# A gated recurrence with a shared expert at its side: units in partitions, a proposal split by ScalarE, turn and logits in one product

## The chip, the cores and the metric

One core of a Trainium2 chip runs the kernel. The metric is the device time of one execution in microseconds (us); less is better. Matrix products run on TensorE (PE, its weight loads PEld), elementwise work on VectorE (DVE), activations on ScalarE (ACT), small integer work and indirect DMAs on GpSimd (POOL), and most DMAs are issued by SyncE (SP).

## The reference

Two layers over x, seen by the kernel as 128 steps of a batch of 32 with 128 features, 4096 tokens in all. Layer 0 is a GRU and, on its output, a mixture of experts; layer 1 is a tanh recurrence and a quantised MLP. The change lies in layer 0, whose step is (prop is true at every fourth step):

```python
def step(h, inp):
    x_t, prop = inp
    z = sigmoid([x_t, h] @ Wz + bz);  r = sigmoid([x_t, h] @ Wr + br)
    h_cand = tanh([x_t, r * h] @ Wh + bh)
    h_new = (1 - z) * h + z * h_cand
    h_next = where(prop, tanh(h_new @ Wp + bp), h_new)
    return h_next, h_new
a, g = split(h @ Ws1 + bs1);  ys = (a * gelu(g)) @ Ws2 + bs2   # shared expert
logits = (h @ Wr + br) / 1.5            # 12 experts, the two highest are taken
x = x + ys + (the two experts' outputs, weighted by a softmax of two)
```

## The kernel before

The kernel has three stages. The first runs the GRU over the steps and does the shared expert and the router beside it; the second runs 75 tiles of tokens through the 12 experts; the third is layer 1. Only the first stage and its two ends are touched.

**A quad.** Four steps of the recurrence are a quad (`gru_quad`, one on each of PE, ACT and DVE, called for quads 0 to 31; the middle ones in a hardware loop). The state is held with features in partitions and the batch of 32 in columns. Operands are split into a high and a low float16 part, so a gate is three products of 32 columns. A step s goes round the engines:
- PE adds the products of the new part of the state (`g_e_p`) to the gates r and z, high parts first, then the low ones (L648, called from `gru_quad`).
- ACT takes tanh of r (L1010), then of z (L1012).
- DVE makes the high part of r*h (L1244), the full one (L1245) and the low part (L1247), then the same three of the kept state (L1250 to L1254).
- PE adds the candidate's three products; ACT takes its tanh (L1014); DVE makes the high, full and low part of the new share (L1259 to L1262) and the state h2 (L1267); meanwhile PE adds the kept share, then the new one for the next step.
- After step 3 PE adds the products of the proposal instead, ACT takes its tanh with a bias column (L1025), DVE doubles it into a high part, a full one and a low one (L1234, L1235, L1237), and the next quad's PE adds wait for these.

**Side work.** An order written out by hand puts the other work of PE into the gaps of a quad. A step has two gaps: gap 1 between the gates' adds and the candidate's, gap 2 between the candidate's adds and those for the next step; the boundary is what stands between the proposal's adds and the next quad's. A float32 product is two MATMULs in the trace, a float32 transposition one. The side work is: the input's three gate products of the next quad with their bias (`x_part`: L636, L640), four products of the shared expert's first layer of the quad before (`shared_up`, L658; tokens in partitions, bias of 256 columns in two MATMULs through `add`), the turn of its activation by PE (L761, L762) with a copy by ACT (L1044), two products of its second layer (`shared_down`, through `add`) with biases (L772), the logits (L665, L666) and the turn of h (L662) at the boundary, and the ranks of the router (L768, L769). ACT copies h to `h_tok` (L1035), splits a piece of an expert's weights (L1030) and takes the Gelu (L1040); DVE does the router (L1289 to L1298), the product with the Gelu (L1304), the sum with the residual (L1309), `place` (L1313) and its share of the weights (L1282).

**POOL** turns the router's choice into rows and sends the tokens of a quad with two indirect DMAs (`experts_of`, `rows_of` L542 to L556, `send` L563), in the order rows of quad j, experts of quad j+1, send of quad j. The second stage begins when the last send has landed.

**SP's queue** at the start: weights and inputs, then three moves of the split biases (L416) for which PE waits, then the loads of expert weights (L419) and the rest.

Of the kernel before, what the change touches and what calls it, by code (L numbers as in the profile page):

```python
# [20 lines left out]
F16 = mybir.dt.float16  # L21
# [6 lines left out]
P = 128  # L28
# [5 lines left out]
E = 12  # L34
# [21 lines left out]
BX_AT, RB_AT = N_BIAS, N_BIAS + P  # L56
ROWS = BIAS_ROWS + 2
# [11 lines left out]
def build(nc, x_t, x_tok, h0_t, gru_w, gru_wp, gru_bp, we1, we2, ws1, ws2, wr, bias,  # L69
          rnn_wx, rnn_wh, rnn_b, w1_t, w2_t, ln1_w, ln1_b, b1, ln2_w, ln2_b, b2, out):  # L70
    with ExitStack() as ctx:
# [12 lines left out]
        ident = sb("ident", [P, P])  # L84
# [13 lines left out]
        w_prod = sb("w_prod", [P, 2, P], F16)  # L98
        scale_row = sb("scale_row", [P, P], BF16)
        wp_sb = sb("wp_sb", [P, P])  # L100
        bp_sb = sb("bp_sb", [P, 1])
# [7 lines left out]
        wr_sb = sb("wr_sb", [P, E])  # L109
# [49 lines left out]
        s_at = sb("s_at", [P, HS])  # L159
# [70 lines left out]
        sq_out = sb("sq_out", [P, D])  # L230
# [58 lines left out]
        hT_done = sem("hT_done")  # L289
        h_tok_ready = sem("h_tok_ready")  # L290
        lg_done = sem("lg_done")
# [5 lines left out]
        sT_done = sem("sT_done")  # L297
        s_at_ready = sem("s_at_ready")
# [6 lines left out]
        rank_done = sem("rank_done")  # L305
# [53 lines left out]
        ROUTER_STEPS = 3  # L359
# [13 lines left out]
        rank_at = D  # L373
        count_at, wsum_at = 2 * E, 3 * E
# [24 lines left out]
        def _(sp):  # L399
# [6 lines left out]
            sp.dma_start(bp_sb[:, :], gru_bp).then_inc(gru_in, 16)  # L406
# [4 lines left out]
            sp.dma_start(wr_sb[:, :], wr).then_inc(ffn_in, 16)  # L411
# [3 lines left out]
            for part in range(3):  # L415
                sp.dma_start(bias3[part:part + 1, :].rearrange("a (r n) -> a r n", n=P),  # L416
                             bias_p[:, part, :]).then_inc(bias_moved, 16)
            def load_weights(c):
                sp.dma_start(w_stage[c % 2][:, 0:W_CHUNK], we1[:, c * W_CHUNK:(c + 1) * W_CHUNK])\  # L419
                  .then_inc(w1_in[c % 2], 16)  # L420
# [72 lines left out]
        def _(pool):  # L493
# [16 lines left out]
            pool.wait_ge(gru_in, 16 * 4)  # L510
# [12 lines left out]
            pool.wait_ge(ffn_in, 16 * 3)  # L523
            pool.tensor_scalar(ws1_sb[:, :], ws1_sb[:, :], 0.5, None, ALU.mult).then_inc(w_scaled, 1)
            pool.tensor_scalar(wr_sb[:, :], wr_sb[:, :], 0.5, None, ALU.mult).then_inc(w_scaled, 1)
# [3 lines left out]
            def experts_of(j):  # L529
# [6 lines left out]
                pool.tensor_tensor(any_q[:, :], hot_q[:, 0, :], hot_q[:, 1, :], ALU.add).then_inc(any_ready, 1)  # L536

# [81 lines left out]
        def _(pe):  # L619
            pe.wait_ge(consts, 11)  # L620
            pe.wait_ge(gru_in, 16 * 4)
            pe.wait_ge(w_scaled, 1)
            pe.wait_ge(w_split, 7)
            pe.wait_ge(bias_moved, 48)
# [29 lines left out]

            def shared_up(p, part):

                at = slice(part * HS // 2, (part + 1) * HS // 2)
                return pe.matmul(a_ps[:, at], h2[p][:, :, :], ws1_sb[:, at], start=(part == 0), stop=False,  # L658
                                 skip_group_check=True)

            def turn_h(p):
                pe.transpose(t_ps[:, 0:P], h2[p][:, :, :], ident[:, :]).then_inc(hT_done, 1)  # L662

            def logits(p):
                pe.matmul(l_ps[:, 0:E], h2[p][:, :, :], wr_sb[:, :], start=True, stop=False)  # L665
                pe.matmul(l_ps[:, 0:E], ones_b[:, :], bias3[:, BR_AT:BR_AT + E], start=False,  # L666
                          stop=True).then_inc(lg_done, 1)

            def shared_bias(half):
                add(a_ps[:, half * HS:(half + 1) * HS], ones_b[:, :],  # L670
                    bias3[:, BS1_AT + half * HS:BS1_AT + (half + 1) * HS])

            def gru_quad(k, p, last=False):
# [3 lines left out]
                for s in range(QUAD):  # L677
# [3 lines left out]
                    if s == 0:  # L681
                        pe.wait_ge(hp_ready, 3 * q + 1)
                        add_high(r_at, w_new, 1, h_prev_p)
                        add_high(z_at, w_new, 0, h_prev_p)
                        pe.wait_ge(hp_ready, 3 * q + 3)
                        add(r_at, w_new[:, 0, 1, :], h_prev_p[:, 1, :]).then_inc(r_gate, 1)
                        add(z_at, w_new[:, 0, 0, :], h_prev_p[:, 1, :]).then_inc(z_gate, 1)
# [7 lines left out]

# [989 lines left out]
```

## Time and profile before

| | us |
|---|---|
| median of 3 runs | 754.98 (753.16 to 755.35) |
| the profiled execution, its own time | 755.83 |
| its span, first to last instruction | 754.0 |
| start to the first activation of the recurrence | 15.77 |
| quads 0 to 30 | 318.52 |
| quad 31 and what follows until the first expert tile reaches PE | 24.86 |
| experts and layer 1 | 394.85 |

The span is what the rows of the trace cover; 1.8 us of the execution's time lie around it. In the rows below a time is counted from the first instruction. A row of a timeline gives start, duration, engine (a q marks its queue), line, operation, what is written from what, shapes, how many in a row are merged (x2: two of the same tile and line with no idle time between), and in brackets the idle time of the engine before it with what ended it. PEclk is the granted TensorE clock as a share of 2.4 GHz: 0.50 is the lower level, 1.2 GHz, and 1.00 the higher.

### The profile page before, as it was taken

What the parts mean: (1) busy time and instruction counts of PE and PEld (TensorE: products, weight loads), DVE (VectorE), ACT (ScalarE), POOL (GpSimd) and SP (SyncE); (2) the same over time, 40 slices, a digit from 0 to 9 for tenths busy, and PEclk for the clock granted to TensorE, in tenths of its full rate; (3) what the DMA queues carried; (4) which work ended last, traced back from release to release, by engine and by line L of the source; (5) the groups of instructions that cost most, each with busy time, mean ns of one, the idle gap of its engine ahead of it and who ended that gap; (6) DMA issues with size and microseconds to landing.
All of it is one profiled execution on the core that took longest, in us unless ns stands there. A gap on an engine that the chain in (4) does not pass through costs nothing.

```text
span 754.0 us, 20195 instructions
## 1 busy us (share of the span) xinstructions
PE 651.8 (86%) x5163; PEld 522.4 (69%) x5168; DVE 505.6 (67%) x2364; ACT 328.1 (44%) x1219; POOL 246.0 (33%) x525
## 2 busy tenths in 40 slices
PE   2889999999999999994899999999947788988862
PEld 1668888777777777773677777777736577876741
DVE  4687777887777887888544444444421488899885
ACT  1333333333333333331344444444422478888874
POOL 4044343444343444445000000000025666665221
PEclk9985555566666666665899999999985557578655
DMA  6700000000000000002111111111112112211001
GB/s 220 298 25 23 30 30 30 30 22 23 30 30 30 30 22 23 30 26 64 43 53 51 50 52 49 49 52 52 51 34 60 43 46 57 56 56 53 28 15 29
DMA packets 42682, 37.44 MB, mean 50 GB/s; under 512 B 7233, under 2 KB 39200, under 8 KB 42272
## 3 DMA queue, kind: packets, MB, share of 16 engines
q1 hardware_dynamic: 37692, 28.36, 12.1%
q0 software_dynamic: 4096, 8.40, 3.6%
q10 hardware_dynamic: 868, 0.39, 0.2%
q8 instruction: 10, 0.16, 0.1%
q14 instruction: 16, 0.13, 0.1%
HBM read 22.90 MB, written 12.06 MB: 46 GB/s over the span
## 4 chain that ended last, share of the span: by engine, by line
PE 56%; DVE 17%; issue 10%; ACT 7%; POOL 5%; DMA 4%; DVEq 1%; SPq 0%; ACTq 0%; POOLq 0%
PE bank L648 12%; PE bank L861 10%; PE bank L871 7%; PE bank L846 4%; PE bank L636 4%; PE bank L864 3%; POOL we_sb L581 3%; PE bank L658 3%; PE bank L945 2%; DVE g_rh L1245 2%; DVE g_rh_p L1247 2%; PE bank L665 2%; PE bank L912 2%; ACT g_r L1010 2%; DVE g_e_p L1259 1%
## 5 line engine op out<-in xcount | busy, mean ns | idle before, releaser
L581 POOL DMA_INDIRECT we_sb<-slots_out,slot x64 | 66.3, 1036 | 228.5 <-DMA slots_out<-e_y 204.2
L861 PE MATMUL bank<-we_sb,xg_t 128*128 x450 | 98.6, 329 | 0.0
L658 PE MATMUL bank<-ws_sb,h 128*128 128x128 f32 x256 | 96.1, 480 | 0.0
L1072 ACT ACTIVATE e_at<-bank 128x384 f32<-128x384 f32 x75 | 36.8, 490 | 103.5 <-PE bank L846 103.5
L945 PEld LDWEIGHTS bank<-r_t,rwh_sb 128*128 128x128 f32 x254 | 61.9, 286 | 28.4 <-ACT r_t L1158 22.8
L945 PE MATMUL bank<-r_t,rwh_sb 128*128 128x32 f32 x254 | 64.0, 342 | 12.2 <-ACT r_t L1158 11.6
L563 POOL DMA_INDIRECT slots_in<-h_tok,sent x64 | 66.0, 1031 | 26.0 <-issue 25.5
L1014 ACT ACTIVATE g_c<-bank 128x32 f32<-128x32 f32 x128 | 25.2, 197 | 105.8 <-PE bank L648 105.8
L636 PE MATMUL bank<-xt_sb,gx 128*128 (+1 forms) x192 | 57.7, 396 | 12.1 <-DMA bias<-bias_p 12.1
L648 PEld LDWEIGHTS bank<-g_rh_p,w_prod 128*128 128x128 f16 x384 | 35.9, 114 | 45.6 <-DVE g_rh_p L1244 13.9
L1010 ACT ACTIVATE g_r<-bank 128x32 f32<-128x32 f32 x128 | 25.2, 197 | 96.1 <-PE bank L648 96.1
L871 PEld LDWEIGHTS bank<-we_sb,e_at 128*128 128x128 f32 x450 | 59.9, 191 | 6.5 <-issue 1.8
L1424 DVE TENSOR_TENSOR xg_t<-bank,xg_t 128x128 f16<-128x128 f32 x75 | 21.8, 291 | 63.1 <-ACT xg_t L1064 63.1
L658 PEld LDWEIGHTS bank<-ws_sb,h 128*128 128x128 f32 x256 | 63.9, 310 | 0.1
L1436 DVE SCALAR_TENSOR_TENSOR e_act<-bank,e_gl 128x384 f32<-128x384 f32 x75 | 41.8, 557 | 32.9 <-PE bank L864 32.9
L871 PE MATMUL bank<-we_sb,e_at 128*128 x450 | 62.5, 275 | 1.3 <-ACT e_at L1072 1.3
L648 PE MATMUL bank<-g_rh_p,w_prod 128*128 128x32 f16 x384 | 50.2, 199 | 14.9 <-DVE g_rh L1245 5.2
L861 PEld LDWEIGHTS bank<-we_sb,xg_t 128*128 128x128 f16 x450 | 42.9, 98 | 20.7 <-issue 0.7
L648 PE MATMUL bank<-g_e_p,w_new 128*128 128x32 f16 x669 | 50.7, 188 | 3.8
L636 PEld LDWEIGHTS bank<-xt_sb,gx 128*128 128x128 f32 x192 | 42.0, 270 | 11.9 <-issue 11.8
L648 PEld LDWEIGHTS bank<-g_na_p,w_kept 128*128 128x128 f16 x669 | 41.0, 113 | 13.3 <-ACT g_c L1014 5.0
L542 POOL TENSOR_TENSOR pick<-hot_q,where_q 128x24 f32<-128x24 f32 x32 | 7.5, 235 | 128.8 <-DVE where_q L1313 128.8
(216 smaller groups left out, 1712.4 us busy)
## 6 DMA issues: line engine op xcount, KB each, us to landing
xg<-slots_in SPq DMA_DIRECT2D x75, 64.0 KB, 1.8
slots_out<-e_y SPq DMA_DIRECT2D x75, 64.0 KB, 1.6
e_gl<-in_we SPq DMA_DIRECT2D x32, 144.0 KB, 2.1
we_sb<-in_we SPq DMA_DIRECT2D x1, 2304.0 KB, 17.9
res<-in_x_tok SPq DMA_DIRECT2D x1, 2048.0 KB, 12.5
res<-x SPq DMA_DIRECT2D x16, 128.0 KB
out<-o_sb SPq DMA_DIRECT2D x32, 64.0 KB, 1.7
xt_sb<-in_x_t SPq DMA_DIRECT2D x1, 1792.0 KB, 8.0
```

Source lines behind the costliest of these rows:

```text
L563: pool.indirect_dma_start(out=slots_in, out_offset=bass.IndirectOffsetOnAxis(ap=sent[:, k, j:j + 1], axis=0), in_=h_tok[:, j, :], in_offse ...
L581: pool.indirect_dma_start(out=y_got[:, k, 2 * m + p, :], out_offset=None, in_=slots_out, in_offset=bass.IndirectOffsetOnAxis(ap=slot[:, k, ...
L636: pe.matmul(gate_input(p, g), gx[:, g, :], xt_sb[:, ds(q * P, P)], start=(g != 2), stop=False, skip_group_check=True)
L648: return pe.matmul(dst, w, v, start=False, stop=False, skip_group_check=True)
L658: return pe.matmul(a_ps[:, at], h2[p][:, :, :], ws1_sb[:, at], start=(part == 0), stop=False, skip_group_check=True)
L846: mm = pe.transpose(et_ps[:, c * P:(c + 1) * P], e_act[p][:, c * P:(c + 1) * P], ident[:, :])
L861: pe.matmul(ps[p][:, 0:HR], xg_t[p][:, x_part, :], we1_p[:, ds(e * (2 * HR) + (at + w_part * W_LO), HR)], start=(x_part == 0 and w_part == ...
L871: pe.matmul(ey_ps[p][:, 0:D], e_at[p][:, c * P:(c + 1) * P], we2_sb[:, ds(e * HR + c * D, D)], start=(c == 0), stop=False)
L945: pe.matmul(rx_ps[p][:, s * BATCH:(s + 1) * BATCH], rwh_sb[:, :], prev, start=False, stop=False, skip_group_check=True).then_inc(r_done, 1)
L1010: act.activation(g_r[:, :], r_ps[p][:, z_cols(s)], ACT.Tanh, scale=0.5 / W_SCALE).then_inc(r_tanhed, 1)
L1072: act.activation(e_at[p][:, :], et_ps[:, 0:HR], ACT.Copy).then_inc(e_at_ready, 1)
L1436: dve.scalar_tensor_tensor(e_act[p][:, :], ea_ps[p][:, 0:HR], 1.0 / W_SCALE, e_gl[p][:, :], ALU.mult, ALU.mult).then_inc(e_act_ready, 1)
```

## The change

- **Shared expert.** Its first layer now has the weights stationary and the tokens moving, so units lie in partitions: no turn of the activation, no copy by ACT, and the bias is a column that ACT's Gelu (two of 128x128 for one of 128x256) and DVE's product (two for one) take with them.
- **Proposal.** Its bias is a product of 32 columns on PE (`prop_bias`). ACT takes the tanh twice, first straight into the high float16 part, then in float32; DVE makes the low part from these. The doubled weights that this needs for step 0 are kept (`w_first`).
- **Turn and logits.** One float32 product with 140 columns, the identity beside the router's weights (`head`), into one bank; the router's bias is added by DVE.
- **Side work, one per gap.** Step 0: one bias and half of `shared_down`, then the other half. Steps 1 and 2: one `shared_up` in each gap. Step 3: `ranks` and `x_part` 1, then `x_part` 0. Boundary: `x_part` 2, `prop_bias`, `head`. The bias of x is moved into that of the second layer.
- **DVE, ACT, POOL.** The high part of the kept state goes ahead of the low part of r*h. The router is spread over steps 0 and 1, `place` and the product with the Gelu go to step 3, ACT's split of weights to step 0 and DVE's to step 2. POOL copies the router's choice for later. `place` of the quad before is now in the same quad.
- **Start.** One DMA fewer and five more on SP ahead of the moves of the biases, one more on ACT, and three small moves more for which PE waits.

The diff, cut to its core:

```diff
+            sp.dma_start(head_w[:, P:P + E], wr).then_inc(ffn_in, 16)
+            sp.dma_start(br_row[:, :], bias[...].to_broadcast([P, E])).then_inc(ffn_in, 16)
+            for c in range(4):
+                sp.dma_start(bs1_col[:, c:c + 1], bias[...].rearrange("r n -> n r"))...
             for part in range(3):
                 sp.dma_start(bias3[part:part + 1, :]..., bias_p[:, part, :]).then_inc(bias_moved, 16)
+                sp.dma_start(bias3[3 + part:4 + part, BS2_AT:BS2_AT + P], ...).then_inc(bias_moved, 16)
# POOL, experts_of
                 pool.tensor_tensor(any_q[:, :], hot_q[:, 0, :], hot_q[:, 1, :], ALU.add)...
+                pool.tensor_copy(top_v[:, j, :], top[j % 2][:, 0:2]).then_inc(top_kept, 1)
+                pool.tensor_copy(top_i[:, j, :], tix[j % 2][:, 0:2]).then_inc(top_kept, 1)
# PE
+            def prop_bias(p):
+                add(zc_ps[p][:, prop_cols], bias3[:, BP_AT:BP_AT + P], scale_row[:, 0:BATCH])
             def shared_up(p, part):
-                return pe.matmul(a_ps[:, at], h2[p][:, :, :], ws1_sb[:, at], ...)
+                return pe.matmul(a_ps[:, part * P:(part + 1) * P], ws1_sb[:, part * P:(part + 1) * P], h2[p][:, :, :], ...)
+            def head(p):
+                pe.matmul(t_ps[:, 0:P + E], h2[p][:, :, :], head_w[:, :], start=True, stop=True).then_inc(head_done, 1)
                     if s == 0:
-                        pe.wait_ge(hp_ready, 3 * q + 1)
-                        add_high(r_at, w_new, 1, h_prev_p)
+                        pe.wait_ge(hp_hi, q + 1)
+                        add_high(r_at, w_first, 1, h_prev_p)
...
                     if s == 0 and valid(q - 2):
-                        shared_down(q - 2)
+                        pe.wait_ge(rank_ready, q - 1)
+                        down_bias()
+                        shared_down(q - 2, 0)
                     if s == 1 and side:
-                        shared_up(o, 1)
-                        shared_bias(0)
+                        shared_up(o, 0)
                     if s == 2 and side:
-                        shared_up(o, 3).then_inc(sh_done, 1)
-                    if s == 2 and valid(q + 1):
-                        x_bias(o, 1)
+                        shared_up(o, 2)
+                    if s == 3 and side:
+                        if valid(q - 2):
+                            pe.wait_ge(rank_ready, q - 1)
+                        ranks(q - 1)
                     if s == 3 and valid(q + 1):
-                        x_part(q + 1, o, 2)
+                        x_part(q + 1, o, 1)
...
-                    if s == 0 and side:
-                        shared_up(o, 0)
-                    if s == 0 and valid(q + 1):
-                        x_product(q + 1, o, 1)
+                    if s == 0 and valid(q - 2):
+                        shared_down(q - 2, 1)
                     if s == 1 and side:
-                        shared_up(o, 2)
-                        shared_bias(1)
-                    if s == 2 and valid(q + 1):
+                        shared_up(o, 1)
+                    if s == 2 and side:
+                        shared_up(o, 3).then_inc(sh_done, 1)
+                    if s == 3 and valid(q + 1):
                         x_part(q + 1, o, 0)
-                    if s == 3 and side:
-                        ranks(q - 1)
-                        down_bias()
-                        shared_turn(q - 1)
...
-                        logits(p)
-                        turn_h(p)
+                        x_part(q + 1, o, 2)
+                        prop_bias(o)
+                        turn_h(q, p)
...
+            def turn_h(q, p):
+                    pe.wait_ge(lg_read, q)
+                pe.wait_ge(h_ready, 4 * q + 4)
+                head(p)
# ACT
                     act.activation(g_z[:, :], ...)
+                    if s == 0 and side:
+                        keep_h(q - 1)
                     act.activation(g_c[:, :], ...)
-                    if s == 0 and side:
-                        keep_h(q - 1)
-                    if s == 1:
+                    if s == 0:
                         weights_high(k, p)
                     if s == 2 and side:
                         shared_gelu(q - 1)
-                    if s == 3 and side:
-                        shared_copy(q - 1)
-                    act.activation(h_prev[:, :], zc_ps[p][:, prop_cols], ACT.Tanh, scale=1.0 / W_SCALE,
-                                   bias=bp_sb[:, :]).then_inc(prop_tanh, 1)
+                    act.activation(h_prev_p[:, 0, :], zc_ps[p][:, prop_cols], ACT.Tanh, ...).then_inc(hp_hi, 1)
+                    act.activation(h_prev[:, :], zc_ps[p][:, prop_cols], ACT.Tanh, ...).then_inc(prop_tanh, 1)
...
-                act.activation(s_gl[:, :], a_ps[:, HS:2 * HS], ACT.Gelu).then_inc(s_gelu, 1)
+                for c in range(2):
+                    act.activation(s_gl[:, c * P:(c + 1) * P], a_ps[:, (2 + c) * P:(3 + c) * P], ACT.Gelu,
+                                   bias=bs1_col[:, 2 + c:3 + c]).then_inc(s_gelu, 1)
# DVE
-                        dve.tensor_scalar(h_prev_p[:, 0, :], h_prev[:, :], 2.0, None, ALU.mult)...
+                        dve.tensor_tensor(h_prev_p[:, 1, :], h_prev[:, :], h_prev_p[:, 0, :], ALU.subtract)...
                         dve.tensor_scalar(h_prev2[:, :], h_prev[:, :], 2.0, None, ALU.mult).then_inc(hp_ready, 1)
-                        dve.tensor_tensor(h_prev_p[:, 1, :], h_prev2[:, :], h_prev_p[:, 0, :], ALU.subtract)...
...
+                    if s == 0 and side:
+                        dve.wait_ge(h_tok_ready, q)
+                        router_logits(q - 1, 1 - p)
...
+                    if s == 0 and side:
+                        router_top(q - 1, 1 - p)
...
+                    if s == 1 and side:
+                        router_index(q - 1, 1 - p)
-                    if s == 2 and side:
-                        shared_act(q - 1)
-                    if s == 3:
+                    if s == 2:
                         weights_low(q, p)
+                    if s == 3 and side:
+                        place(q - 1)
+                        shared_act(q - 1)
```

## Rows read from the trace of the kernel before

**Rows 1.** Sums by stretch: busy times with counts, PEclk, DMA share, GB/s.

```profile
15.77:25.29 9.52, 7.05 (x73) 5.34 (x73) 6.68 (x44) 2.55 (x15) 0.00 (x0) 1.00 1.00 420
25.29:334.29 309.00, 293.21 (x2787) 238.22 (x2788) 244.74 (x1618) 103.76 (x511) 126.15 (x351) 0.64 0.11 35
334.29:359.15 24.86, 13.06 (x101) 10.38 (x101) 19.76 (x92) 4.36 (x20) 12.54 (x32) 0.57 0.17 52
```

**Rows 2.** Timeline of ACT, quad 9.

```profile
108.75 0.20 ACT L1010 ACTIVATE g_r<-bank 128x32 f32<-128x32 f32 x1 [0.92 <-PE bank L648]
108.84 0.19 ACT L1012 ACTIVATE g_z<-bank 128x32 f32<-128x32 f32 x1
...
111.23 0.20 ACT L1010 ACTIVATE g_r<-bank 128x32 f32<-128x32 f32 x1 [0.96 <-PE bank L648]
...
115.74 0.20 ACT L1010 ACTIVATE g_r<-bank 128x32 f32<-128x32 f32 x1 [0.58 <-PE bank L648]
...
117.84 0.29 ACT L1025 ACTIVATE h_prev<-bank,bp_sb 128x32 f32<-128x32 f32 x1
119.05 0.20 ACT L1010 ACTIVATE g_r<-bank 128x32 f32<-128x32 f32 x1 [0.92 <-PE bank L648]
```

**Rows 3.** Timeline of ACT, quad 0, which has no side work of a quad before.

```profile
17.87 0.20 ACT L1010 ACTIVATE g_r<-bank 128x32 f32<-128x32 f32 x1 [0.85 <-PE bank L648]
...
19.97 0.20 ACT L1010 ACTIVATE g_r<-bank 128x32 f32<-128x32 f32 x1 [0.52 <-PE bank L648]
```

**Rows 4.** Timeline of ACT, step 0 of quad 28.

```profile
303.90 0.20 ACT L1010 ACTIVATE g_r<-bank 128x32 f32<-128x32 f32 x1 [0.90 <-PE bank L648]
...
305.99 0.20 ACT L1010 ACTIVATE g_r<-bank 128x32 f32<-128x32 f32 x1 [0.66 <-PE bank L648]
```

**Rows 5.** Sums by stretch, columns as in group 1: quad 9, and step 0 of quad 28.

```profile
108.75:119.05 10.30, 10.12 (x94) 8.58 (x95) 8.11 (x54) 3.32 (x18) 4.33 (x12) 0.50 0.08 27
303.90:305.60 1.70, 1.59 (x21) 1.36 (x21) 1.28 (x9) 0.68 (x4) 0.00 (x0) 0.99 0.31 87
```

**Rows 6.** Timeline of PE, step 3 of quad 9, gap 1 and its end.

```profile
115.57 0.78 PE L636 MATMUL bank<-xt_sb,gx 128*128 x2
116.14 0.32 PE L640 MATMUL bank<-scale_row,bias 128*128 128x128 bf16 x1
116.24 0.51 PE L648 MATMUL bank<-g_rh_p,w_prod 128*128 128x32 f16 x3
```

**Rows 7.** Timeline of PE, a product in step 0 of quad 28.

```profile
304.75 0.47 PE L658 MATMUL bank<-ws_sb,h 128*128 128x128 f32 x2
```

**Rows 8.** Timelines of PE and DVE, boundary of quads 9 and 10.

```profile
117.59 0.21 PE L648 MATMUL bank<-g_e_p,w_new 128*128 128x32 f16 x1
...
118.25 0.18 DVE L1234 TENSOR_SCALAR h_prev_p<-h_prev 128x32 f16<-128x32 f32 x1 [0.20 <-ACT h_prev L1025]
...
118.55 0.19 DVE L1237 TENSOR_TENSOR h_prev_p<-h_prev,h_prev_p 128x32 f16<-128x32 f32 x1
```

**Rows 9.** Timeline of ACT, quad 1, the first Gelu.

```profile
31.20 1.28 ACT L1040 ACT_TABLE_LOAD   x1
32.49 0.38 ACT L1040 ACTIVATE s_gl<-bank 128x256 f32<-128x256 f32 x1
```

**Rows 10.** Timelines of SP's queue and PE at the start.

```profile
7.12 2.37 SPq L416 DMA_DIRECT2D bias<-bias_p  x3
9.54 0.46 SPq L419 DMA_DIRECT2D e_gl<-in_we  x1
...
12.11 0.77 PE L636 MATMUL bank<-xt_sb,gx 128*128 128x128 f32 x2 [12.11 <-DMA bias<-bias_p]
```

**Rows 11.** Timelines of ACT, DVE, POOL at the end of the stage.

```profile
341.11 0.20 ACT L1010 ACTIVATE g_r<-bank 128x32 f32<-128x32 f32 x1 [0.57 <-PE bank L648]
...
345.23 0.23 POOL L542 TENSOR_TENSOR pick<-hot_q,where_q 128x24 f32<-128x24 f32 x1 [2.44 <-DVE where_q L1313]
...
353.60 1.02 POOL L563 DMA_INDIRECT slots_in<-h_tok,sent  x1 [0.50 <-POOL sent L556]
```

More of the change, by code:

```diff
@@ L653, in add_high @@
                 add(dst, w[:, 1, g, :], v[:, 0, :])
+            def prop_bias(p):
+                add(zc_ps[p][:, prop_cols], bias3[:, BP_AT:BP_AT + P], scale_row[:, 0:BATCH])
             def shared_up(p, part):
[L657 to L671, printed above, removed]
+                return pe.matmul(a_ps[:, part * P:(part + 1) * P], ws1_sb[:, part * P:(part + 1) * P], h2[p][:, :, :],
+                                 start=(part == 0), stop=False, skip_group_check=True)
+            def head(p):
+                pe.matmul(t_ps[:, 0:P + E], h2[p][:, :, :], head_w[:, :], start=True, stop=True).then_inc(head_done, 1)
             def gru_quad(k, p, last=False):
@@ L792, in _ @@
             o = 1
-            pe.wait_ge(h_ready, 4 * QUADS)
-            pe.wait_ge(lg_read, QUADS - 1)
-            logits(o)
-            shared_down(QUADS - 2)
-            turn_h(o)
-            pe.wait_ge(s_act_ready, QUADS - 1)
-            shared_up(o, 0)
-            shared_bias(0)
-            shared_bias(1)
-            for part in range(1, 4):
+            turn_h(QUADS - 1, o)
+            pe.wait_ge(rank_ready, QUADS - 1)
+            down_bias()
+            shared_down(QUADS - 2, 0)
+            shared_down(QUADS - 2, 1)
+            for part in range(4):
                 mm = shared_up(o, part)
@@ L1020, in gru_quad @@
                         shared_gelu(q - 1)
-                    if s == 3 and side:
-                        shared_copy(q - 1)
                 if not last:
                     act.wait_ge(prop_done, q + 1)
-                    act.activation(h_prev[:, :], zc_ps[p][:, prop_cols], ACT.Tanh, scale=1.0 / W_SCALE,
-                                   bias=bp_sb[:, :]).then_inc(prop_tanh, 1)
+                    act.activation(h_prev_p[:, 0, :], zc_ps[p][:, prop_cols], ACT.Tanh, scale=1.0 / W_SCALE)\
+                       .then_inc(hp_hi, 1)
+                    act.activation(h_prev[:, :], zc_ps[p][:, prop_cols], ACT.Tanh, scale=1.0 / W_SCALE)\
+                       .then_inc(prop_tanh, 1)
             def weights_high(k, p):
@@ L1059, in _ @@
             act.wait_ge(gap_ready, 1)
-            act.activation(th[:, :], v_gap[:, :], ACT.Tanh, scale=0.5).then_inc(th_ready, 1)
+            act.activation(th[:, :], v_gap[:, :], ACT.Tanh, scale=0.5 / TAU).then_inc(th_ready, 1)
             def copy_in(i, p):
@@ L1254, in gru_quad @@
                     dve.tensor_tensor(g_na_p[:, 1, :], g_na[:, :], g_na_p[:, 0, :], ALU.subtract).then_inc(na_ready, 1)
-                    if s == 1 and side:
-                        router(q - 1, 1 - p, 0)
+                    if s == 0 and side:
+                        dve.wait_ge(h_tok_ready, q)
+                        router_logits(q - 1, 1 - p)
                     dve.wait_ge(c_tanh, t + 1)
@@ L1323, in _ @@
                 gru_quad(k, 1)
+            router_logits(QUADS - 1, 1)
+            router_top(QUADS - 1, 1)
+            router_index(QUADS - 1, 1)
             add_shared(QUADS - 2)
-            place()
-            router(QUADS - 1, 1, 0)
-            router(QUADS - 1, 1, 1)
             dve.wait_ge(l1_in, 16 * 10)
@@ L1332, in _ @@
             shared_act(QUADS - 1)
[L1333 to L1334 removed]
             dve.wait_ge(count_done, 1)
+            place(QUADS - 1)
             count = l_ps[:, count_at:count_at + E]
```

184 lines of the change are left out of this document (88 added, 96 removed).

## The prediction

> **What bounds the kernel now.** I first cut the span into stretches. The recurrence's quads 1 to 30 take 309.00 us, 10.30 each; quad 0 takes 9.52; from quad 31 to the first expert tile it is 24.86 [rows 1]. The change touches nothing behind that tile, so its 394.85 us stand. PE is busy 95% of the 309 us, but a busy PE in a chain of short waits says little. So I read the chain instead: from one tanh of r (g_r) to the next. In quad 9 step 0 takes 2.48, steps 1 and 2 together 4.51, step 3 up to the proposal's tanh 2.10, and from there to the next quad's g_r 1.21 [rows 2]: 10.30. In quad 0, with nothing of an earlier quad beside it, a step takes 2.10 [rows 3]. That is the chain alone, PE to ACT to DVE to PE to ACT to DVE. So .38 in step 0 and .31 in steps 1 and 2 are side work that reaches into the chain, .69 a quad, and step 3 has none.
>
> Is it PE's side work? Quad 9 ran at a granted clock of .50, the 1.2 GHz level; step 0 of quad 28, with the same side work, ran at .99, the 2.4 GHz level [rows 5], and took 2.09 [rows 4]. So in step 0 it is PE time: four float32 products in two gaps. In steps 1 and 2 part of it is DVE's router, which the change spreads out as well.
>
> **Prices at 1.2 GHz.** A float32 product holds PE .57 until the next group, a 128-column bf16 bias .10 [rows 6], so 32 columns cost .03. At 2.4 GHz the pair of MATMULs takes .47 where it takes .78 at the lower level [rows 6, 7]: .31 less.
>
> **Steps 0 to 3.** Each gap now holds one product, .57; gap 1 of step 0 adds a bias, .67; step 3 holds the ranks and .67 (two MATMULs of 12 columns, under .03 each), then .67. Do these fit? Step 3 of quad 9 has x_part, .67, in its gap 1, and in gap 2 the ranks, two biases and two transpositions, and took 2.10, the chain alone [rows 2, 6]. No gap of the new order within a step holds over .05 more than this. So I take 2.10 for all four steps: .69 less than in quad 9. The bounds are 0 and .05 more for each of eight gaps, .4 a quad at the worst. On DVE the product with the Gelu and place move into the slack of step 3, and weights_low from step 3 to step 2; beside them the chain's DVE work of a step has not changed, as the high part of the kept state only changes places with a wait. Moving ACT's split of weights (cover: half a step without a tanh) I cost at nothing; without that cover it would be .4.
>
> ACT has one new collision. The last shared_up is now in gap 2 of step 2, so the Gelu can start only some .4 before the next g_r, and it is two operations with a bias column. The 256-wide one took .38 [rows 9]; a bias column made a 32-wide tanh .29 instead of .20 [rows 2]. If that .09 holds ACT only in its latency the pair passes in time; if it holds the engine both times, g_r is some .1 late. I take .05, bounds 0 and .11. Removed with it: ACT's copy of the turned activation, which lay beside other work.
>
> **The boundary.** Here the change pulls both ways. The chain: before, DVE started .41 after the proposal's tanh and its low part .30 later, and g_r came .50 after that [rows 2, 8]. Now ACT writes the high part itself, its second tanh starts .09 later (as g_z follows g_r [rows 2]), lasts .20 without a bias, and DVE makes the low part at once, .12 after its end as now: .09 + .20 + .12 + .50 = .91 instead of 1.21, so .30 less. But in front of the adds of the new quad PE now has, where logits and the turn were hidden: x_part .67, prop_bias .03, head .57 and .02 for its 12 more columns. From the last proposal MATMUL at 117.59 the tanh comes at .25 [rows 2, 8]. The block ends at .02 + .67 + .03 + .59 = 1.31 after that MATMUL; four high adds and the low one follow, .15, and g_r .25 behind the last: 1.71. Less .25, this is 1.46 from tanh to g_r, against 1.21 before. So at the lower clock ACT's split buys nothing and the boundary costs .25 more. The bounds are .91, PE out of the way, and 1.6.
>
> **A quad at 1.2 GHz:** 4 x 2.10 + 1.46 + .05 = 9.91 against 10.30, .39 less. Thirty quads give -11.7. The first Gelu loads its table, 1.28 [rows 9]; it now does so behind the late shared_up and not right after the tanh, so up to 1.28 more falls on the chain: +1.2. Quad 0 has no side work to lose and gets the block: 4 x 2.10 + 1.46 = 9.86 for 9.52, +.3. The first three steps of quad 31, 6.82 from 334.29 to 341.11 [rows 1, 11], become 6.35: -.5.
>
> **The start.** PE starts at 12.11, when the biases' moves have landed [rows 10]. SP issues four more loads ahead of them, at .46 each as its ordinary ones [rows 10]; these end about when the split biases are ready, as SP stood idle for them. Then three small moves lie between the large ones: they add at most 3 x .46 = 1.4 and at least the two ahead of the last large one if a short one issues in half of that, .5. I take +.9.
>
> **The tail.** The last send starts at 353.60, 12.5 after the last step's g_r, and POOL leads to it without a pause from 345.23, when place of quad 30 releases it, 4.1 after that g_r [rows 11]. Place now stands behind h2 of the last step, some 2.0 after g_r; POOL starts 2.1 earlier and has two copies more, about .2 each: -1.6. Nearest other end: 0, if the last head or the ranks come late, as the four shared_up stand before them.
>
> **Sum:** -11.7 + 1.2 + .3 - .5 + .9 - 1.6 = -11.4. The execution profiled took 755.83, .85 above the median of the runs, so on the median's scale 754.98 - 11.4 = 743.6; I say 744.
>
> **The rivals.**
> 1. *The boundary runs at the higher clock* (.06). Both float32 products of the block cost .31 less, 1.46 becomes .84, and the chain's .91 holds: a quad is 9.31, thirty save .6 more each, 18 in all: 726. For: 309 us have a mean clock of .64, so the higher level is granted in part of each later quad. Against: in quad 9 it was not granted at all with PE busy 98% [rows 5], and the change takes work off PE: per quad two bias MATMULs of 256 columns, two transpositions and one of h. By the Trainium skill (TensorE: Matmul & The Clock Gate, Part 1: The HAM clock gate) the clock is low by default and activity releases it; a block without a pause at the boundary could do so. By that rule the time would be this rival's; the trace agrees with it only in part, as quad 9 shows.
> 2. *The gaps were not what stretched the steps* (.04). Then steps stay at 2.48 and 2.25, only the boundary changes: 30 x .25 + .9 + .3 + 1.2 - 1.6 = +8, 763. Quad 28 speaks against it.
> 3. *ACT reloads its table* (.03), the case for slower: the Gelu with a bias in step 2, two of them, would make ACT load a table of 1.28 [rows 9] in each quad on the way to g_r of step 3. Thirty times 1.28 is 38: 782. It decides from .38 a quad on. Against: between quads 1 and 30 Tanh, copy and Gelu already alternate after one load.
> 4. *The gaps overrun a little everywhere* (.1): up to .3 a quad, 744 to 753; the change then does most of what it says.
>
> My own case has .77, with 736 to 749 around it from the bounds of ACT, start, tail and boundary.
>
> **How the numbers follow.** The time is that of my case, 744. The range must leave out no more than 2 in 10 and reaches to the milder half of rivals 1 and 4: 732 to 751. A measurement of this kernel tells about .3% from nothing, 2.3 us: faster means under 752.7. My case, rival 1 and nearly all of rival 4 lie there: .91. Rivals 2 and 3 are slower: .05 with a little of each taken off for a half effect. The same: .04.
>
> **What the new profile would show.** Right: g_r to g_r of 2.10 in steps 0 to 2 at .50 clock; 1.4 to 1.5 from the first proposal tanh to g_r, with PE busy throughout and head its last group; PE's first product near 13; the last send 11 after the last step's g_r; two table loads in the stage. Wrong: a boundary near .9 at the lower clock (then PE's block does not hold it), steps over 2.2, or a stretch 25 to 334 whose clock is near 1.00.

## The result, and the profile after

The changed kernel takes 749.36 us in the median of four runs (748.84 to 750.08), the one before 754.97 (753.16 to 755.35): a ratio of 0.9938, with an interval of 0.9924 to 0.9952. It is 5.6 us faster where 11 were forecast. The profiled execution took 750.08 with a span of 748.1, 5.9 less than the span before.

Sums by stretch of the kernel after, cut at the same events as [rows 1] (columns: length, busy time with count of PE, PEld, DVE, ACT, POOL, PEclk, DMA share, GB/s):

```profile
0.00:16.36 16.36, 2.34 (x16) 2.08 (x17) 7.18 (x20) 1.29 (x2) 8.43 (x26) 1.00 0.53 154
16.36:26.37 10.01, 7.14 (x72) 5.36 (x72) 6.27 (x43) 2.54 (x15) 0.00 (x0) 1.00 1.01 430
26.37:331.18 304.81, 295.00 (x2607) 247.00 (x2607) 226.40 (x1589) 99.78 (x541) 133.03 (x418) 1.00 0.12 36
331.18:354.60 23.42, 11.47 (x90) 9.33 (x89) 19.32 (x91) 4.08 (x20) 12.60 (x30) 0.82 0.19 57
354.60:748.10 393.50, 336.10 (x2193) 264.42 (x2193) 227.43 (x591) 216.17 (x673) 99.08 (x116) 0.81 0.16 46
```

Quads 1 to 30 went from 309.00 to 304.81, where 298.5 had been forecast; nearly the whole miss is in this row. A warning on its clock of 1.00: the first change of the clock that this trace records is at 342.9, so ahead of that the figure rests on no record. The durations tell the level: a float32 pair takes .77 in the fence on the boundary below, as the .78 at 1.2 GHz in [rows 6] and not the .47 at 2.4 GHz in [rows 7]. In the experiment that moves the second Gelu, whose quads are otherwise built alike, the trace does record the clock there: .50 from 162 to 352.

Timeline of ACT in the kernel after, quad 9 and the start of quad 10, answering [rows 2]:

```profile
108.25 0.20 ACT L1003 ACTIVATE g_r<-bank 128x32 f32<-128x32 f32 x1 [1.25 <-PE bank L657]
...
110.45 0.20 ACT L1003 ACTIVATE g_r<-bank 128x32 f32<-128x32 f32 x1 [0.51 <-PE bank L657]
...
113.61 0.20 ACT L1009 ACTIVATE g_c<-bank 128x32 f32<-128x32 f32 x1 [0.77 <-PE bank L657]
114.23 0.63 ACT L1035 ACTIVATE s_gl<-bank,bs_col 128x128 f32<-128x128 f32 x2 [0.42 <-PE bank L669]
114.74 0.20 ACT L1003 ACTIVATE g_r<-bank 128x32 f32<-128x32 f32 x1
...
116.85 0.20 ACT L1017 ACTIVATE h_prev_p<-bank 128x32 f16<-128x32 f32 x1 [0.85 <-PE bank L657]
116.94 0.19 ACT L1019 ACTIVATE h_prev<-bank 128x32 f32<-128x32 f32 x1
...
118.38 0.20 ACT L1003 ACTIVATE g_r<-bank 128x32 f32<-128x32 f32 x1 [1.25 <-PE bank L657]
```

Step 0 takes 2.20, steps 1 and 2 together 4.29, step 3 to the proposal's tanh 2.11, and from there to g_r 1.53: 10.13. The forecast was 9.91. The .22 are .10 in step 0, .08 in step 2 (of which .05 had been taken) and .07 at the boundary. For each the profile suggests a cause, which the experiments then test.

*Step 0.* Timeline of DVE in the kernel after, the first product of step 0 and of step 1:

```profile
108.58 0.19 DVE L1238 SCALAR_TENSOR_TENSOR g_rh_p<-g_r,h_prev 128x32 f16<-128x32 f32 x1 [1.10 <-ACT g_r L1003]
...
110.68 0.19 DVE L1238 SCALAR_TENSOR_TENSOR g_rh_p<-g_r,h 128x32 f16<-128x32 f32 x1
```

The same product starts .33 after g_r in step 0 and .23 after it in step 1. It has two waits in the source: for g_r, and behind it for the doubled state (hp_ready; `h_prev` in the row), which was written 1.1 us earlier.

*Step 2.* The two Gelus hold ACT from 114.23; g_r of step 3 follows at 114.74 with no idle time ahead of it. It comes 1.13 after g_c, where 1.05 is usual.

*The boundary.* Timelines of PE and DVE in the kernel after, between quads 9 and 10, answering [rows 8]:

```profile
116.40 0.41 PE L657 MATMUL bank<-g_e_p,w_new 128*128 128x32 f16 x3
...
116.65 0.77 PE L645 MATMUL bank<-xt_sb,gx 128*128 x2
...
117.22 0.31 PE L649 MATMUL bank<-scale_row,bias 128*128 128x128 bf16 x1
...
117.32 0.23 PE L657 MATMUL bank<-scale_row,bias 128*128 128x32 bf16 x1
...
117.33 0.19 DVE L1228 TENSOR_TENSOR h_prev_p<-h_prev,h_prev_p 128x32 f16<-128x32 f32 x1
117.39 0.82 PE L673 MATMUL bank<-head_w,h 128*128 128x140 f32 x2
...
118.00 0.37 PE L657 MATMUL bank<-h_prev_p,w_first 128*128 128x32 f16 x6
```

ACT's high part is written by 117.05 and DVE's low part by 117.52, and the adds that want them start at 118.00. PE has no pause: x_part .67, prop_bias .07, head .61. So PE's block sets the boundary, as forecast; the boundary is .07 longer than forecast, most of it because prop_bias costs .07 and not .03, and the block starts .03 later.

### The profile page after: what moved, and what is told of

It is laid out like the page before. It is cut to its first block, busy times and chain, and to the rows that moved or that the text cites. A ratio compares the mean times of both kernels' runs of the same rounds, so it can differ in the third digit from the quotient of the medians.

```text
span 748.1 us, 19906 instructions
## 1 busy us (share of the span) xinstructions
PE 652.0 (87%) x4975; PEld 528.2 (71%) x4976; DVE 486.6 (65%) x2334; ACT 323.9 (43%) x1250; POOL 253.1 (34%) x589
## 4 chain that ended last, share of the span: by engine, by line
PE 62%; DVE 13%; issue 8%; POOL 7%; ACT 5%; DMA 3%; SPq 1%; DVEq 1%; POOLq 0%; ACTq 0%
PE bank L657 14%; PE bank L852 10%; PE bank L645 8%; PE bank L862 7%; PE bank L669 5%; POOL we_sb L590 4%; PE bank L837 4%; PE bank L855 3%; PE bank L673 3%; ACT g_r L1003 3%; DVE g_rh_p L1238 2%; DVE g_rh L1239 2%; DMA we_sb<-slots_out,slot 2%; DVE xt_sb L1564 2%; POOL rsq L614 2%
## 5 line engine op out<-in xcount | busy, mean ns | idle before, releaser
L669 PE MATMUL bank<-h,ws_sb 128*128 128x128 f32 x256 | 97.8, 488 | 0.0
L645 PE MATMUL bank<-xt_sb,gx 128*128 (+1 forms) x192 | 74.6, 493 | 12.7 <-DMA bias<-bias_p 12.7
L936 PEld LDWEIGHTS bank<-r_t,rwh_sb 128*128 128x128 f32 x254 | 60.2, 279 | 30.1 <-ACT r_t L1151 25.0
L540 POOL TENSOR_SCALAR hot_q<-iota_e,tix 128x12 f32<-128x12 f32 x64 | 20.3, 324 | 148.5 <-DVE tix L1295 148.5
L657 PE MATMUL bank<-g_rh_p,w_prod 128*128 128x32 f16 x384 | 55.6, 202 | 13.5 <-DVE g_rh L1239 5.1
L657 PEld LDWEIGHTS bank<-g_rh_p,w_prod 128*128 128x128 f16 x384 | 33.6, 113 | 46.5 <-DVE g_rh_p L1244 16.7
L669 PEld LDWEIGHTS bank<-h,ws_sb 128*128 128x128 f32 x256 | 65.5, 317 | 0.0
L645 PEld LDWEIGHTS bank<-xt_sb,gx 128*128 128x128 f32 x192 | 49.7, 319 | 12.9 <-issue 12.3
L657 PE MATMUL bank<-g_e_p,w_new 128*128 128x32 f16 x669 | 57.8, 192 | 0.2
L855 PE MATMUL bank<-bias,scale_row 128*128 x150 | 49.4, 329 | 0.0
## 6 DMA issues: line engine op xcount, KB each, us to landing
res<-in_x_tok SPq DMA_DIRECT2D x1, 2048.0 KB, 11.7
```

The source lines that it names most:

```text
L645: pe.matmul(gate_input(p, g), gx[:, g, :], xt_sb[:, ds(q * P, P)], start=(g != 2), stop=False, skip_group_check=True)
L657: return pe.matmul(dst, w, v, start=False, stop=False, skip_group_check=True)
L669: return pe.matmul(a_ps[:, part * P:(part + 1) * P], ws1_sb[:, part * P:(part + 1) * P], h2[p][:, :, :], start=(part == 0), stop=False, sk ...
L855: mm = pe.matmul(ps[p][:, 0:HR], scale_row[:, :], bias3[:, ds(e * (2 * HR) + (B1_AT + at), HR)], start=False, stop=True)
L936: pe.matmul(rx_ps[p][:, s * BATCH:(s + 1) * BATCH], rwh_sb[:, :], prev, start=False, stop=False, skip_group_check=True).then_inc(r_done, 1)
```

## The experiments

All eleven start from the changed kernel unless said otherwise. Times are medians, ratios are to the kernel before with their 95% interval; that kernel's own median, taken beside them, was 755.37 (the wait, the light boundary, no split, the split alone), 754.30 (both Gelu runs, biases early, all three) and 755.15 (one bias between, and the last two). "Boundary" is the time from the first proposal tanh to g_r in quad 9.

**The wait in step 0.** The fulfilled wait goes first.

```diff
+                    if s == 0:
+                        dve.wait_ge(hp_ready, 2 * q + 2)
                     dve.wait_ge(r_tanhed, t + 1)
                     if s > 0:
                         dve.wait_ge(h_ready, t)
-                    else:
-                        dve.wait_ge(hp_ready, 2 * q + 2)
```

> The changed kernel, with one thing altered: on DVE, ahead of the high part of r*h of step 0, the wait for the doubled state comes before the wait for the tanh of r, not behind it. My theory: in the changed kernel a wait that is long fulfilled stands behind the one that counts and starts that product 0.33 us after g_r instead of 0.23. Then step 0 falls from 2.20 to 2.10, 31 quads save 0.105 each, 3.3 us: 746. Rival, the side work in gap 1 of step 0 (bias and half of the second layer) holds the candidate's adds: then step 0 stays at 2.20 and the time at 749.4.

Measured 746.82, 0.9883 [0.9861, 0.9906]. Timelines of ACT and DVE of this kernel in step 0 of quad 9, whose g_r is at 107.57:

```profile
107.80 0.19 DVE L1238 SCALAR_TENSOR_TENSOR g_rh_p<-g_r,h_prev 128x32 f16<-128x32 f32 x1 [1.00 <-ACT g_r L1003]
...
109.67 0.20 ACT L1003 ACTIVATE g_r<-bank 128x32 f32<-128x32 f32 x1 [0.51 <-PE bank L657]
```

The product starts .23 after g_r and step 0 takes 2.10; steps 1 to 3 and the boundary stayed as they were. So the order of the two waits costs .105 a quad in quads 2 to 31, which are built by the hardware loop. In quads 0 and 1, which stand outside the loop, it is the other way round. Timelines of ACT and DVE at the start of quad 1, the changed kernel first and then this one:

```profile
26.37 0.20 ACT L1003 ACTIVATE g_r<-bank 128x32 f32<-128x32 f32 x1 [1.31 <-PE bank L657]
26.60 0.19 DVE L1238 SCALAR_TENSOR_TENSOR g_rh_p<-g_r,h_prev 128x32 f16<-128x32 f32 x1 [1.05 <-ACT g_r L1003]
...
26.46 0.20 ACT L1003 ACTIVATE g_r<-bank 128x32 f32<-128x32 f32 x1 [1.31 <-PE bank L657]
26.76 0.19 DVE L1238 SCALAR_TENSOR_TENSOR g_rh_p<-g_r,h_prev 128x32 f16<-128x32 f32 x1 [1.12 <-ACT g_r L1003]
```

There the changed kernel's order gives .23 and the swapped one .30. Steps 1 to 3 have the late wait first too, with h_ready behind it, and start .23 after g_r everywhere. So it is not the order in the source by itself. The trace of the changed kernel has an instruction of DVE's sequencer, FUSED_REGOPS of L1237 (the line of the second wait), between g_r and the product, .10 ahead of the latter. It stands there in step 0 of the 30 quads of the loop and in none of the other places; with the swap it is gone. That this instruction is what costs the .105 is read from the trace and not shown by a run of its own.

**The Gelus.** One kernel puts the second Gelu into step 3 (`shared_gelu` called with half 0 in step 2 and half 1 in step 3), the other leaves out the Gelu's bias column.

```diff
                     if s == 2 and side:
-                        shared_gelu(q - 1)
+                        shared_gelu(q - 1, 0)
+                    if s == 3 and side:
+                        shared_gelu(q - 1, 1)
```

> The changed kernel with its second Gelu moved from step 2 to step 3, behind the candidate's tanh. Theory, the pair holds ACT when g_r of step 3 is due: step 2 falls from 2.18 to 2.10, 31 quads save 0.08 each, 2.5 us: 747; in quad 1 the table load stays. Rival, DVE's share of the weights in step 2 is what holds step 3: then step 2 stays at 2.18 and the time at 749.4.

```diff
                     act.activation(..., ACT.Gelu,
-                                   bias=bs1_col[:, 2 + c:3 + c]).then_inc(s_gelu, 1)
+                                   ).then_inc(s_gelu, 1)
```

> The changed kernel with the bias left out of both Gelus (they take no bias column; the gate half of the shared expert lacks its bias). Theory, the bias column holds ACT 0.09 longer each time: the second Gelu starts 0.18 instead of 0.27 behind the first, both end in time, step 2 falls to 2.10, 2.5 us less: 747. Rival, it is that there are two Gelus and that they start late: then they keep their 0.27 and step 2 stays at 2.18.

Measured 747.51, 0.9903 [0.9876, 0.9930], and 747.41, 0.9916 [0.9887, 0.9944]. Timeline of ACT without the bias:

```profile
112.84 0.20 ACT L1009 ACTIVATE g_c<-bank 128x32 f32<-128x32 f32 x1 [0.77 <-PE bank L657]
113.46 0.45 ACT L1035 ACTIVATE s_gl<-bank 128x128 f32<-128x128 f32 x2 [0.42 <-PE bank L669]
113.89 0.20 ACT L1003 ACTIVATE g_r<-bank 128x32 f32<-128x32 f32 x1
```

The pair takes .45 instead of .63 and g_r is 1.05 after g_c. The second Gelu starts .18 after the first where with the bias it starts .27 after it. So the bias column holds ACT .09 longer; it is not latency alone. The Trainium skill (ScalarE: Activation LUTs, What ACT_TABLE_LOAD costs) puts a pointer operand at some 93 ns and lets ACTIVATEs overlap by as much; the .18 between the two pairs agrees.

**The boundary's block.** x_part 2 is left out.

```diff
-                        x_part(q + 1, o, 2)
                         prop_bias(o)
                         turn_h(q, p)
```

> The changed kernel without the third gate product of the input and its bias at the boundary (x_part 2, 0.67 us of PE at 1.2 GHz); the candidate lacks its input part, nothing else is left out. Theory, PE's block sets the boundary: from the proposal's first tanh to g_r it falls from 1.53 until DVE's low part sets it, which starts 0.48 after that tanh and is followed by g_r 0.50 later: 0.98. That is 0.55 a quad, 17 us: 732. Rival, the two tanhs and DVE behind them set it: it stays at 1.5 and the time near 749. If the granted clock rises where PE has less to do, the steps 0 to 2 would change too; I expect no change.

Measured 731.45, 0.9677 [0.9655, 0.9699]; boundary .97, steps as before. So PE's block held the boundary of the changed kernel. Timelines of ACT, DVE and PE without x_part 2:

```profile
111.77 0.20 ACT L1016 ACTIVATE h_prev_p<-bank 128x32 f16<-128x32 f32 x1 [0.85 <-PE bank L657]
...
112.25 0.19 DVE L1227 TENSOR_TENSOR h_prev_p<-h_prev,h_prev_p 128x32 f16<-128x32 f32 x1
112.32 0.42 PE L657 MATMUL bank<-h_prev_p,w_first 128*128 128x32 f16 x6
112.75 0.20 ACT L1002 ACTIVATE g_r<-bank 128x32 f32<-128x32 f32 x1 [0.69 <-PE bank L657]
```

PE's adds begin .55 after the tanh instead of 1.15, .60 earlier, but g_r comes only .56 earlier. The six adds take .42 where they took .37, as the low ones now wait for DVE's low part, which is written at 112.44. So here the chain through the two tanhs and DVE ends last: .48 to the low part and .50 from there, the .98 expected. It is .97 and not the .91 of the forecast, because DVE starts .19 after the second tanh's end and not .12.

**No split.** ACT writes the tanh once; DVE makes both parts again, high part first. The proposal's bias stays on PE.

```diff
-                    act.activation(h_prev_p[:, 0, :], zc_ps[p][:, prop_cols], ACT.Tanh, ...).then_inc(hp_hi, 1)
...
-                        dve.wait_ge(hp_hi, q + 1)
...
+                            dve.tensor_copy(h_prev_p[:, 0, :], h_prev[:, :]).then_inc(hp_hi, 1)
```

> The changed kernel with ACT's split undone: one tanh at the boundary, DVE makes the high, the doubled and the low part as in the kernel before. Theory, PE's block hides the split at the boundary: DVE's low part would start some 0.3 later, g_r could come at 1.2 to 1.3 by the chain, PE allows it only at 1.53, so nothing changes: 749.4 within 1. Rival, the split is what makes the boundary as short as it is: then 0.3 a quad longer, 759.

Measured 749.76, 0.9927 [0.9904, 0.9950], boundary 1.53: no change. In this kernel as it stands ACT's split buys nothing.

**The split alone, in the kernel before,** with the bias column on both tanhs. For room, `y_sum` and `sq_out` share memory with `s_at` and `s_gl`.

```diff
+                    act.activation(h_prev_p[:, 0, :], ..., ACT.Tanh, ..., bias=bp_sb[:, :]).then_inc(hp_hi, 1)
                     act.activation(h_prev[:, :], ..., ACT.Tanh, ..., bias=bp_sb[:, :]).then_inc(prop_tanh, 1)
...
-                        dve.tensor_scalar(h_prev_p[:, 0, :], h_prev[:, :], 2.0, None, ALU.mult)...
```

> The kernel before with ACT's split alone: two tanhs at the proposal, both with the bias column, DVE makes the low part from them; the doubled weights for step 0 are added. PE's logits and turn end 0.54 after the tanh. If a bias column holds ACT (two Gelus with one started 0.27 apart in the changed kernel), the second tanh starts 0.18 behind the first, ends 0.29 later, and with 0.19 until DVE and 0.50 until g_r the boundary takes 1.16 instead of 1.21: 1.5 us less in all, 753.5. Rival, the bias costs only latency: 1.07 and 4.3 us less, 750.7. Second rival, the split gains its whole 0.3 a quad: 746.

Measured 754.07, 0.9980 [0.9969, 0.9992]; boundary 1.16 where it was 1.21, as expected. With a bias column on both, the second tanh starts .19 after the first and lasts .28, which takes back most of what the split gives.

**The biases early.** The three biases of x open their banks in gap 1 of steps 1 and 2, prop_bias goes with the last, and only the products stay where x_part was.

```diff
                     if s == 1 and valid(q + 1):
+                        x_bias(o, 1)
+                        x_bias(o, 0)
...
                     if s == 2 and valid(q + 1):
+                        x_bias(o, 2)
+                        prop_bias(o)
...
-                        x_part(q + 1, o, 2)
-                        prop_bias(o)
+                        x_product(q + 1, o, 2)
                         turn_h(q, p)
```

> The changed kernel with the biases of the next quad's gates and of its proposal moved out of step 3 and the boundary into gap 1 of steps 1 (two of 128 columns) and 2 (one of 128 and the proposal's 32). Theory, PE's block sets the boundary and gap 1 has some 0.25 us idle: from tanh to g_r 1.53 becomes 1.35 (0.107 and 0.072 less), the steps stay as they are, 31 quads save 0.18 each, 5.6 us: 744. Rival, the gaps have no room: steps 1 and 2 grow by 0.1 to 0.2 each and the time stays at 749 or is above.

Measured 739.83, 0.9808 [0.9781, 0.9834]; boundary 1.21 to 1.22 where 1.35 was expected. Timeline of PE there:

```profile
113.66 0.78 PE L645 MATMUL bank<-xt_sb,gx 128*128 x2
114.23 0.68 PE L669 MATMUL bank<-head_w,h 128*128 128x140 f32 x2
114.69 0.37 PE L653 MATMUL bank<-h_prev_p,w_first 128*128 128x32 f16 x6
```

x_product still holds PE .57, but head .46 instead of .61. Either it is its neighbour, a float32 product directly ahead of it, or something else that moved with the biases. So:

**One bias between.** As the last, but prop_bias stands between x_product and head.

```diff
                         x_product(q + 1, o, 2)
+                        prop_bias(o)
                         turn_h(q, p)
```

> e7 with the proposal's bias product of 32 columns put back between the input's product and head at the boundary. In e7 the boundary fell by 0.32, where the biases' own time is 0.18. Theory: the rest, 0.14, is that head's first MATMUL directly follows another float32 one, and then takes 0.23 until the second instead of 0.375. Then this small bias costs 0.072 of its own and 0.14 for the break: boundary 1.43, 31 quads, 6.6 us over e7: 746.5. Rival, the 0.14 came from elsewhere: only 0.07 more, 1.29, 742.

Measured 746.16, 0.9884 [0.9860, 0.9909]. Timeline of PE:

```profile
115.62 0.78 PE L645 MATMUL bank<-xt_sb,gx 128*128 x2
116.18 0.23 PE L653 MATMUL bank<-scale_row,bias 128*128 128x32 bf16 x1
116.25 0.82 PE L669 MATMUL bank<-head_w,h 128*128 128x140 f32 x2
116.86 0.37 PE L653 MATMUL bank<-h_prev_p,w_first 128*128 128x32 f16 x6
```

The boundary is 1.43: .07 for the bias itself and .15 for head, which takes .61 again. A 32-column bias costs 6.3 us over the run by where it stands, about three times what its own time explains (.07 in 31 quads, 2.2 us).

**All three:** the wait first, the Gelus apart, the biases early.

> The changed kernel with all three at once: the wait of step 0 in the other order, the second Gelu in step 3, the biases in gap 1 of steps 1 and 2. Theory, the three are independent: a quad takes 10.13 - 0.105 - 0.08 - 0.18 = 9.77, 11 us less in all: 738. Rival, one takes the place of another (with the steps shorter by 0.18 the gaps hold less): 741 to 744.

Measured 734.37 (733.76 to 734.68), 0.9733 [0.9711, 0.9755]: faster than both kernels. Timeline of ACT in a quad of this kernel:

```profile
103.93 0.20 ACT L1005 ACTIVATE g_r<-bank 128x32 f32<-128x32 f32 x1 [0.93 <-PE bank L653]
...
106.03 0.20 ACT L1005 ACTIVATE g_r<-bank 128x32 f32<-128x32 f32 x1 [0.51 <-PE bank L653]
...
108.14 0.20 ACT L1005 ACTIVATE g_r<-bank 128x32 f32<-128x32 f32 x1 [0.85 <-PE bank L653]
...
110.24 0.20 ACT L1005 ACTIVATE g_r<-bank 128x32 f32<-128x32 f32 x1
...
112.35 0.20 ACT L1021 ACTIVATE h_prev_p<-bank 128x32 f16<-128x32 f32 x1 [0.60 <-PE bank L653]
...
113.56 0.20 ACT L1005 ACTIVATE g_r<-bank 128x32 f32<-128x32 f32 x1 [0.93 <-PE bank L653]
```

Four steps of 2.10 each: the chain alone, with all of the side work in it. What is left above it is the boundary, 1.21. The kernel is 3.6 us faster than expected, as the early biases had brought .32 a quad and not .18.

**The split again, with PE out of the way.** The edit of "no split" on the light boundary (again without x_part 2) and on all three.

> e4 (the third gate product of the input and its bias left out, so the candidate lacks its input part) with ACT's split undone as in e5. Theory: with PE out of the way the split is worth what the blind working gave it. From tanh to g_r e4 took 0.974; with DVE making high, doubled and low part it is 1.21 to 1.3, some 0.27 a quad, 8 us more than e4: 740. Rival, the split is worth nothing anywhere: 731.5.

> e8 with ACT's split undone. In e8 PE's block allows g_r 1.214 after the tanh. Without the split the chain alone takes 1.21 to 1.3, so the boundary becomes the larger of the two: 0 to 0.1 a quad more, 734 to 737. Rival, the split gives e8 its whole 0.3: 743.

Measured 735.57, 0.9740 [0.9718, 0.9763], and 734.31, 0.9729 [0.9706, 0.9752]. On the light boundary the split is worth 4.1 us, half of the 8 expected; on all three it is worth nothing (734.37 with it), as the boundary is 1.21 either way. Timelines of ACT and DVE, the light boundary without the split:

```profile
112.71 0.20 ACT L1016 ACTIVATE h_prev<-bank 128x32 f32<-128x32 f32 x1 [0.85 <-PE bank L657]
...
113.03 0.24 DVE L1225 CAST h_prev_p<-h_prev 128x32 f16<-128x32 f32 x1
...
113.31 0.19 DVE L1228 TENSOR_TENSOR h_prev_p<-h_prev,h_prev_p 128x32 f16<-128x32 f32 x1
...
113.81 0.20 ACT L1002 ACTIVATE g_r<-bank 128x32 f32<-128x32 f32 x1 [0.90 <-PE bank L657]
```

This boundary is 1.10 (1.09 in the mean of quads 2 to 30) and not the 1.21 of [rows 2, 8]: the tanh without a bias column lets DVE start .32 after it instead of .41. So of the .30 that the forecast gave to the split, .12 belongs to the bias that moved to PE, .12 (1.09 to .97) to the split itself, and .06 is not gained, as DVE starts later behind the second tanh.

## Why the prediction was right at the boundary and wrong in the sum of a quad

**The stretches** (span, forecast against measured; the quads' forecast is of thirty at -.39 with the table load apart):

| | forecast | measured |
|---|---|---|
| start | +.9 | +.6 |
| quad 0 | +.3 | +.5 |
| quads 1 to 30 | -11.7 and +1.2 | -4.2 |
| quad 31, three steps | -.5 | -.3 |
| from there to the first expert tile | -1.6 | -1.1 |
| experts and layer 1 | 0 | -1.3 |
| sum | -11.4 | -5.9 |

**The step that failed is the sum of a quad at 1.2 GHz, 4 x 2.10 + 1.46 + .05 = 9.91;** it is 10.13.
- "As the high part of the kept state only changes places with a wait": this took DVE's chain in step 0 as unchanged. It had gained a wait, on hp_ready behind that on g_r, which costs .105 in the loop. The wait did not come with that swap but with the split: before, DVE waited for the doubled state ahead of its low part, and now that part does without it. This was given no bounds at all, while the bounds spent on the gaps were not needed: steps 1 and 3 are 2.11 and 2.10.
- The boundary: PE's block was the right mechanism (light boundary, no split), and its size 1.53 for 1.46, inside the bounds of .91 and 1.6. prop_bias was priced by its columns, .03, and holds PE .07.
- The Gelu: .05 taken, bounds 0 and .11, measured .08. Of the two cases that the prediction set side by side, latency or engine held, the second holds.

Together .22 a quad, 6.5 us over 29. A second, smaller part is the base: quad 9, 10.30, stood for all, while quads 2 to 30 had a mean of 10.27, in part as a step at the 2.4 GHz level like that in [rows 4] was shorter (quad 28 took 9.91); .03 a quad, .8 us, of what was to be gained was gained before.

**The table load** went the other way. It stands in quad 1 as said, and step 2 there took 3.08, .90 over its neighbour's; but quad 1 of the kernel before was already .75 longer than quad 9 (11.05, its load in [rows 9]), and quad 1 now is .80 longer. The term of +1.2 was nearly 0: the prediction counted the new cost and left the old one in the base.

**The tail.** POOL's release came 2.07 after the last g_r, as forecast (2.0), and so 2.05 earlier. From it to the last send, 353.60 - 345.23 = 8.37 became 349.03 - 339.75 = 9.28. Up to the send of quad 30 it was 3.08 and is 3.11: the two copies cost next to nothing. From there to the rows of quad 31 it is .67 less, as the second half of that send took 1.63 before, beside a large operation of DVE, and takes .96 now. From there to the last send it is 1.55 more, and this lies in two small operations of POOL beside two large ones of DVE. Timelines of POOL and DVE in the kernel after:

```profile
340.38 0.20 POOL L559 TENSOR_TENSOR pick<-pick 128x6 f32<-128x6 f32 x1
...
345.68 1.10 DVE L1351 TENSOR_TENSOR past<-ends,iota_t 1x912 f32<-1x912 f32 x1
345.83 1.02 POOL L559 TENSOR_TENSOR pick<-pick 128x6 f32<-128x6 f32 x1
346.81 1.10 DVE L1354 TENSOR_TENSOR past_spare<-past,spare 1x912 f32<-1x912 f32 x1
346.93 1.04 POOL L561 TENSOR_TENSOR pick<-pick 128x2 f32<-128x2 f32 x1
347.94 1.09 DVE L1357 TENSOR_REDUCE start_s<-past_spare 1x76 f32<-1x912 f32 x1
348.05 0.20 POOL L563 TENSOR_TENSOR sent_f<-pick 128x2 f32<-128x2 f32 x1
```

The operation at 345.83 ends with DVE's, and took .20 a quad earlier; beside the reduction, which reads one tile, POOL's is .20 again. The Trainium skill (GPSIMD Engine Reference, 1. Specifications) has POOL's SBUF interfaces shared with VectorE and contended by DVE instructions with two SBUF inputs; the trace agrees with it, but no run here moved the two apart, so the cause is read and not shown.

**The start.** PE's first product came at 12.66 for 12.11. The six moves take SP .60 to .65 each, where the three took .79, so SP is done with them at 11.11 instead of 9.49; but PE begins 1.55 after that and not 2.62. Why the last one lands sooner stays open. The forecast of +.9 had bounds of .5 and 1.4 around the .6.

**The rivals.** 1, the higher clock at the boundary: out. PE was busy 97% of the 305 us, with an unbroken block at each boundary, and the pairs keep the duration of the lower level throughout. By the rule of the Trainium skill cited there, activity releases the clock; this trace does not bear it out at the boundary, and the time by that rule would have been this rival's 726. (Its 9.31 a quad leaves out the .05 for ACT; with it 9.36 and some 728. In the tail, two copies of .2 off 2.1 make -1.7 and not -1.6. Neither matters here.) 2, the gaps did not stretch the steps: out, as steps 1 and 3 are at 2.11 and all three in one kernel gives four steps of 2.10 with the side work in the gaps. 3, a table load in each quad: out, the stage has one for the Gelu. 4, an overrun of up to .3 a quad, for 744 to 753: the time lies there and the .22 is of its size, but the mechanism is not; the gaps fit, and it was a wait, an activation's bias and a small product.

**What stays open:** the 1.3 us less behind the first expert tile, where nothing was changed. The eleven experiments lie lower there too, between 392.0 and 393.9, also the one built on the kernel before (393.7). And no run takes the gain of the steps apart: how much of the .69 in steps 0 to 2 came from PE's shorter side work and how much from the router's new places on DVE is not shown.

## What to carry to other kernels

Where a chain of short waits is the bound, list for each instruction on the chain the waits that it has now, not only its duration. A fulfilled wait behind the decisive one in a hardware loop, or a bias column on an activation just ahead of the chain, cost about .1 us each time round here and shows in no busy share. Which order of two waits is the better one differed here inside and outside the loop, so look in the trace for an instruction of the sequencer between the wait and the work. Price a small product by where it stands, and try float32 products back to back. Before an engine's work in the chain is shortened, check which engine's block ends last there: here three changes worth 15 us lay in order and place, and the split on ACT, which looked like the gain, was worth nothing until PE was out of its way.

## What the runs showed of the hardware

- An instruction of DVE with two waits, the fulfilled one second, started .33 after its releaser in the hardware loop and .23 outside it; with the fulfilled one first it was .23 in the loop and .30 outside.
- A bias column held ACT .09 longer on a Gelu of 128x128 (starts .27 apart and not .18), not only the result.
- DVE started .41 after the start of a 128x32 tanh with a bias column and .32 after one without.
- At 1.2 GHz a float32 product of 140 columns holds PE .46 directly behind another float32 product and .61 behind a bf16 one of 32 columns; that small product itself takes .07. (Seen at one place, with the bias taken away and put back.)
- Two operations of POOL on 128x6 and 128x2 took 1.02 and 1.04 us beside a DVE TENSOR_TENSOR of 1x912, and .2 otherwise.
